# Graph attention on one core: slot copies from two engines, and another order of TensorE's sums

## The edit

A batch of 8 is now issued per engine: SyncE issues slots 0 to 7 of a half, ScalarE slots 8 to 15, each with its own semaphore, and each loads its registers before it waits. ScalarE's copies stand in its stream after the rescale factor and at the end of the group's body. The gathers are counted by 2 semaphores instead of 4, so GpSimd waits for block k-2 to have landed before it issues block k (before: k-4). It waits for the two copy semaphores where it waited for one. TensorE makes all sums of a group's first half ahead of the next targets, slot targets and turned scores.

```diff
-READY = 4
+READY = 2
...
+            s_copied = [ssem(f"slots_copied{b}") for b in range(2)]
+
+            def slot_batch(h, b, engine):
+                n = 2 * h + b
+                if n >= READY:
+                    _, ready = nc.values_load_multi_w_load_instructions(
+                        ready_row[:, n * READY:(n + 1) * READY], engines=[engine], min_val=16 * BLK, max_val=16 * BLK * -(-NB_TILES // READY))
+                else:
+                    ready = [16 * BLK] * (n + 1)
+                _, places = nc.values_load_multi_w_load_instructions(
+                    place_row[:, n * BATCH:(n + 1) * BATCH], engines=[engine], min_val=0, max_val=RING - 1,
+                    skip_runtime_bounds_check_because="the front masks the places with the ring's length less one")
+                return ready, places
+
+            def slot_copy(eng, h, b, j, place):
+                eng.dma_start(halves[:, h % 3, b * BATCH + j, :], ring[:, ds(place, 1), :].rearrange("p o r -> p (o r)")).then_inc(s_copied[b], 16)
...
@@ SyncE
-                    def copies(h, batches=range(GS // BATCH)):
+                    def copies(h):
+                        ready, places = slot_batch(h, 0, mybir.EngineType.SP)
                         if h >= 3:
                             sp.wait_ge(s["vals"], h - 2)
                         elif h == 2:
                             sp.wait_ge(s["edge_ps"], AHEAD)
...
+                        if h:
+                            sp.wait_ge(s_copied[0], 16 * BATCH * h)
+                        for q, landed in enumerate(ready):
+                            sp.wait_ge(s_g[q], landed)
+                        for j, place in enumerate(places):
+                            slot_copy(sp, h, 0, j, place)
...
@@ GpSimd
                             pool.wait_ge(s_g[k % READY], 16 * BLK * (k // READY))
-                            pool.wait_ge(s["copied"], reuse[i % 8])
+                            pool.wait_ge(s_copied[0], reuse[i % 4 * 2])
+                            pool.wait_ge(s_copied[1], reuse[i % 4 * 2 + 1])
+                        elif k >= READY:
+                            pool.wait_ge(s_g[k % READY], 16 * BLK * (k // READY))
...
@@ TensorE, body
                         spread_drop(g)
-                        sums(g, 0, range(3))
+                        sums(g, 0, range(NB))
                         if nxt:
                             target_parts(g + 1, 1)
                         if second:
                             slot_targets(g + 2)
                         if nxt and (g.n + 1) % CG == 0:
                             turn_edges((g.n + 1) // CG, min(g.n + 3, NG))
-                        sums(g, 0, range(3, NB))
...
@@ ScalarE (its copies(h) is SyncE's with batch 1), start
                         for t in range(2, AHEAD - 2):
                             edge_scores_out(t)
+                        copies(0)
                         turned_out(0)
                         for t in range(AHEAD - 2, AHEAD):
                             edge_scores_out(t)
                         targets_out(g + 1)
+                        copies(1)
+                        copies(2)
...
@@ ScalarE, body
                         exponentials(g)
                         rescale_factor(g)
+                        if 2 * g.n + 3 < 2 * NG:
+                            copies(2 * g.n + 3)
...
                         if second:
                             targets_out(g + 2)
                         if nxt and (g.n + 1) % CG == 0:
                             turned_out((g.n + 1) // CG)
+                        if 2 * g.n + 4 < 2 * NG:
+                            copies(2 * g.n + 4)
...
@@ VectorE, scores
-                        dve.wait_ge(s["copied"], (g.n + 1) * (16 * G))
+                        for b in range(2):
+                            dve.wait_ge(s_copied[b], (g.n + 1) * (16 * BATCH * 2))
```

More of the change, by code:

```diff
@@ L92, in gat_kernel @@
         rows_i = sb("rows_i", [97, NS], i32)
-        block_row, place_row, ready_row, reuse_row = rows_i[0:1, :], rows_i[32:33, :], rows_i[64:65, 0:READY * (NS // BATCH)], rows_i[96:97, 0:NS // BLK]
+        block_row, place_row, ready_row, reuse_row = rows_i[0:1, :], rows_i[32:33, :], rows_i[64:65, 0:READY * (NS // BATCH)], rows_i[96:97, 0:2 * (NS // BLK)]
         flag_row = sb("flag_row", [HEADS, 2, 2, P + 1], f32)
@@ L467, in _ @@
                         V.tensor_scalar(block_1h[:, c0 * P:c1 * P], b5[:, 0:(c1 - c0) * P], pcol[:, 0:1], None, ALU.is_equal).then_inc(s_bout, 1)
-                    link(V.tensor_scalar(ready_base[64:65, :], iota[64:65, 0:TB], -1.0, 512.0, ALU.add, ALU.mult))
+                    link(V.tensor_scalar(ready_base[64:65, :], iota[64:65, 0:TB], -1.0, 1024.0, ALU.add, ALU.mult))
                     ready = ready_row.rearrange("p (b q) -> p b q", q=READY)
@@ L473, in _ @@
                         V.tensor_tensor(ready[:, b0:b1, :], LAG_BANK[n][64:65, BATCH - 1:(c1 - c0) * P:BATCH].unsqueeze(2).broadcast_to((1, b1 - b0, READY)),
-                                        iota[64:65, P + 32:P:-BLK].unsqueeze(1).broadcast_to((1, b1 - b0, READY)), ALU.add).then_inc(s_ready, 1)
+                                        iota[64:65, P + READY * BLK:P:-BLK].unsqueeze(1).broadcast_to((1, b1 - b0, READY)), ALU.add).then_inc(s_ready, 1)
                     dve.wait_ge(s_ready, NQ)
-                    link(V.tensor_scalar(ready_row, ready_row, 5, 7, ALU.logical_shift_right, ALU.logical_shift_left))
+                    link(V.tensor_scalar(ready_row, ready_row, 4, 7, ALU.logical_shift_right, ALU.logical_shift_left))
                     by_chunk = ready_row.rearrange("p (c x) -> p c x", c=TB)
@@ L484, in _ @@
                     link(V.tensor_scalar(place_row, place_row, RING - 1, None, ALU.bitwise_and))
-                    link(V.tensor_scalar(reuse_row, reuse_row, 3, 7, ALU.logical_shift_right, ALU.logical_shift_left))
+                    reuse = reuse_row.rearrange("p (k q) -> p k q", q=2)
+                    link(V.tensor_scalar(reuse[:, :, 0], reuse[:, :, 0], float(BATCH), None, ALU.add))
+                    link(V.tensor_scalar(reuse_row, reuse_row, 4, 7, ALU.logical_shift_right, ALU.logical_shift_left))
+                    link(V.tensor_scalar(reuse[:, :, 1], reuse[:, :, 1], 16.0 * BATCH, None, ALU.max))
                     dve.wait_ge(s_parts, 2)
@@ L561, in lag_rows_out @@
                             S.copy(place_row[:, c0 * P:c1 * P], LAG_BANK[n][32:33, 0:(c1 - c0) * P]).then_inc(s_lag_row, 1)
-                        S.copy(reuse_row, bank[4][96:97, 0:NS // BLK]).then_inc(s_lag_row, 1)
+                        S.copy(reuse_row.rearrange("p (k q) -> p k q", q=2), bank[4][96:97, 0:NS // BLK].unsqueeze(2).broadcast_to((1, NS // BLK, 2))).then_inc(s_lag_row, 1)
                     act.dma_start(wn, w_node).then_inc(s_w, 16)
@@ L716, in gat_kernel @@
         s_again = {g: sem(f"x_again{g}") for g in x_again}
-        s_copied = sem("x_copied_to_out")
+        s_xcopied = sem("x_copied_to_out")
         COPY_AT = [NG - 12 + 2 * n for n in range(ADDED)]
@@ L737, in gat_kernel @@
                      "fcont mfwd mbase mrun cfirst ends_back cols keys keys_t same first_eq last_eq from_first rm1 from_last mx m arg_t arg "
-                     "ex enm drop drop_diag drop_ps carry alpha scaled vals_h vals_ex vals sum_ps added copied").split()
+                     "ex enm drop drop_diag drop_ps carry alpha scaled vals_h vals_ex vals sum_ps added").split()
             s = {n: ssem(n) for n in names}
@@ L837, in start @@
                         for t in range(AHEAD):
-                            if t < 4:
-                                copies(t // 2, [t % 2])
+                            if t in (0, 2):
+                                copies(t // 2)
                             if t + 2 <= AHEAD:
@@ L867, in body @@
                             n = COPY_AT.index(g.n)
-                            sp.dma_start(out_g[n, :, :], x_out[n, :, :]).then_inc(s_copied, 16)
+                            sp.dma_start(out_g[n, :, :], x_out[n, :, :]).then_inc(s_xcopied, 16)
                         if g.n == NG - 3:
@@ L874, in finish @@
                         sp.wait_ge(s["vals"], 2 * g.n)
-                        sp.wait_ge(s["copied"], 16 * NS)
+                        for b in range(2):
+                            sp.wait_ge(s_copied[b], 16 * (NS // 2))
                         for n in range(ADDED + 1, ADDED + 3):
@@ L887, in _ @@
                             i = k - RING // BLK
-                            if i % 8 == 0:
+                            if i % 4 == 0:
                                 _, reuse = nc.values_load_multi_w_load_instructions(
-                                    reuse_row[:, i + 1:i + 9], engines=[mybir.EngineType.Pool], min_val=16 * BATCH, max_val=16 * NS)
+                                    reuse_row[:, 2 * (i + 1):2 * (i + 5)], engines=[mybir.EngineType.Pool], min_val=16 * BATCH, max_val=16 * NS)
```

(19 more changed lines are left out.)

## The program it belongs to

```python
# x: 12500 nodes x 128; src, dst: 200000 edges, sorted by dst; edge_attr: 200000 x 64; 4 heads of 32
h = (relu(layernorm(x)) @ W_node.T).reshape(N, 4, 32)
e = (edge_attr @ W_edge.T).reshape(E, 4, 32)
att = sum(concat([h[src], h[dst], e], -1) * a, -1)
att = where(att > 0, att, 0.2 * att)
m = maximum(segment_max(att, dst), 0.0)
ex = exp(att - m[dst])
denom = segment_sum(ex, dst) + (E - deg)[:, None] * exp(-m)
out = x + segment_sum((ex / denom[dst])[:, :, None] * h[src], dst).reshape(N, 128)
```

## Where the time went without the edit

| what | before |
|---|---|
| time, median of 3 runs | 2161.17 us (2157.61 to 2164.17) |
| the profiled execution | 2160.47 us, span 2158.5 us |
| VectorE (DVE) busy | 1520.6 us, 70% |
| GpSimd (POOL) busy | 1556.1 us, 72% |
| TensorE matmul (PE) busy | 1150.7 us, 53% |
| ScalarE (ACT) busy | 171.4 us, 8% |
| slot copies | 1664, of 66 KB, issued by SyncE |
| mean share of the 16 DMA engines, q1 and q0 | 36.6% and 23.1% |

### One profiled run, no edit

How to read it: one execution, slowest core, us unless ns; L and a number is a source line. 1 busy time by engine, 2 the same in 40 slices (tenths; PEclk the granted TensorE clock), 3 DMA queues, 4 the chain that set the end, 5 groups by cost and what they waited for, 6 DMA issues and landing times. The chain is left out here.

```text
span 2158.5 us, 31212 instructions
## 1 busy us (share of the span) xinstructions
PE 1150.7 (53%) x7326; PEld 938.7 (43%) x7327; DVE 1520.6 (70%) x3585; ACT 171.4 (8%) x484; POOL 1556.1 (72%) x1632
## 2 busy tenths in 40 slices
PE   5554655455455555465555555555555545454542
PEld 5413444344344444353444435444444435344432
DVE  8717777666577776686667667776777767777778
ACT  4400000000000000000000000000000000000002
POOL 6577777777777777777777777777777777777730
PEclk9887777677777777677777777768777777667666
DMA  6576665655556665565666666566656666555544
GB/s 207 145 222 188 175 172 161 166 152 171 163 152 175 171 173 156 163 184 158 176 166 166 171 165 186 164 178 168 173 166 172 175 184 164 143 141 142 145 142 153
DMA packets 341323, 361.05 MB, mean 167 GB/s; under 512 B 58637, under 2 KB 290989, under 8 KB 334871
## 3 DMA queue, kind: packets, MB, share of 16 engines
q1 hardware_dynamic: 289959, 251.35, 36.6%
q0 software_dynamic: 50304, 107.57, 23.1%
q10 hardware_dynamic: 880, 0.13, 0.0%
HBM read 229.63 MB, written 18.57 MB: 115 GB/s over the span
## 5 line engine op out<-in xcount | busy, mean ns | idle before, releaser
L153 POOL DMA_INDIRECT gath<-node_table,src_i x1563 | 1510.7, 967 | 499.1 <-issue 490.2
L972 PEld LDWEIGHTS bank<-vals,onehot 128*128 128x128 f32 x3288 | 711.8, 282 | 22.0
L969 PE MATMUL bank<-block_1h,zero_b 128*128 128x411 bf16 x519 | 244.9, 472 | 892.5 <-DVE acc L1248 509.6
L972 PE MATMUL bank<-vals,onehot 128*128 128x137 f32 x3288 | 710.0, 376 | 0.0
L1248 DVE TENSOR_TENSOR acc<-acc,bank 128x411 f32 x622 | 333.2, 536 | 232.1 <-PE bank L972 117.7
L969 PEld LDWEIGHTS bank<-block_1h,zero_b 128*128 128x128 bf16 x519 | 63.2, 122 | 912.9 <-DVE acc L1248 517.0
L1091 DVE TENSOR_TENSOR onehot<-bank,rel_s 128x2048 f32<-128x2048 f32 x104 | 237.1, 2280 | 0.0
L1209 DVE TENSOR_TENSOR vals<-gath,bank 128x2048 f32<-128x2048 f32 (+1 forms) x103 | 234.3, 2275 | 0.2 <-ACT bank L1040 0.2
L1116 DVE TENSOR_TENSOR zs<-gath,te 128x128 f32<-128x128 f32 x52 | 19.9, 382 | 232.1 <-DMA gath<-gath 232.0
L923 PE MATMUL bank<-eattr,w_eatt 128*32 128x512 f32 x368 | 171.0, 608 | 2.4 <-DMA eattr<-edge_attr_in 1.1
L1097 DVE TENSOR_SCALAR onehot_t<-onehot_t,pcol 128x2048 bf16<-128x2048 bf16 x104 | 80.0, 769 | 49.2 <-DMA onehot_t<-slot_keys 49.0
(11 more groups left out here) (219 smaller groups left out, 1038.7 us busy)
## 6 DMA issues: line engine op xcount, KB each, us to landing
gath<-gath SPq DMA_DIRECT2D x1664, 66.0 KB
onehot_t<-slot_keys SPq DMA_DIRECT2D x104, 512.0 KB
eattr<-edge_attr_in SPq DMA_DIRECT2D x46, 1024.0 KB
gath<-node_table,src_i POOLq DMA_INDIRECT x1563
node_table<-onehot SPq DMA_DIRECT2D x14, 462.0 KB, 4.2
gath<-x_in SPq DMA_DIRECT2D x14, 448.0 KB, 4.9
edge_scores<-edge_out SPq DMA_DIRECT2D x49, 64.0 KB
gath<-edge_attr_in SPq DMA_DIRECT2D x3, 1024.0 KB
```

The lines of the kernel that those rows point to most:

```text
L153: nc.gpsimd.indirect_dma_start(out=ring[:, t % RING, :], out_offset=None, in_=table, in_offset=bass.IndirectOffsetOnAxis(ap=src_i[:, t:t + ...
L969: T.matmul(into[:, 0:SPAN * ACC], zero_b[:, :], block_1h[:, 0:SPAN * ACC], start=True, stop=False)
L972: last = T.matmul(at, onehot[:, a, j, :], weighted(g, a)[:, j, :], start=not wide, stop=j == BATCHES[b][-1])
```

## A guess before measuring

GpSimd's gathers were taken to set the loop's pace, leaving the tail to gain: 2161 - 3.7 (last copies) - 1 (sums) = about 2156 us, up to 5 us more if GpSimd's waits go; range 2145 to 2180.

## Timing with the edit

Run time went up by 2.1%.

The kernel after takes 2206.76 us (2203.81 to 2208.45) against 2160.61 us before on the same chip: a ratio of 1.0213, 95% interval 1.0202 to 1.0224, so 46 us slower. That is far outside the range of the prediction, and on its other side.

The account below looks back on a forecast made before the run.

Parts of the forecast that it names:

- GpSimd's nearer wait, for the block two back, should be met: In GpSimd's gather loop: the wait two blocks back, about 10 us, should already be met when reached.
- GpSimd sets the pace, so quicker copies bring little in the loop: In the loop: 1563 gathers set the pace, so quicker copies remove at best GpSimd's 5.6 us of waits for copies.
- Up to 5 us more if GpSimd's waits for copies go: In the loop: a possible gain of up to 5 us beyond the forecast of about 2156 us.
- the gain that I had forecast for the tail: After the last gather: 3.7 us from the wait for the last copies and perhaps 1 us from the sums.
- the whole wait of 3.7 us for the last copies goes: In the tail: copies split over two engines land by about 2089, so VectorE's 3.7 us wait before the last scores goes.
- TensorE's sums in one piece bring 1 us: In the last groups: sums in one piece take perhaps 1 us from VectorE's waits for TensorE.
- 7 us for 8 copies: In the tail: the time assumed for each engine's 8 copies of the last half.
- ScalarE's blocked stream delays a group by some 3 us: In the loop, strongest opposing case: ScalarE, held in copies, delays exponentials; if the ring fills, 1 us per group, about 2210 us.
- the slack: In the loop: VectorE's 4.7 us of mean wait for copies, said to absorb ScalarE's delay, but not always.

## Afterwards

### Why the prediction was wrong

The prediction was 2156 us, 2145 to 2180, with 0.38 for faster and 0.25 for slower. The time was 2206.76 us.

**The main cause.** Counting the gathers on two semaphores instead of four makes GpSimd, which sets the pace, stand ahead of every 112th gather. There the pitch, from one gather's start to the next, goes from 1.25 us to 3.1 to 7.4 us, 13 times, 38.0 us more in sum, where the kernel before has 0.8 us in the same places. With four semaphores put back and all else kept, the time fell from 2206.76 us (1.0213 of the kernel before) to 2165.07 us (1.0038). With two semaphores, and the wait two blocks back that comes with them, as the only change to the kernel before, the time went from 2156.74 to 2189.68 us. Neither that wait by itself (with four semaphores it left the time at 2156.73 us) nor GpSimd's longer program, with twice the register loads and one more wait per block (it is absent where two semaphores were the only change) does it. The smaller part of the loss is 7.8 us at the first reuse of the ring of 32 tile buffers, told below (10.97 us of idle time where the kernel before had 3.19 us). Two semaphores with a farther wait were not run, and why two semaphores do this stays open.

**GpSimd's nearer wait, for the block two back, should be met.** That was right: added to the kernel before, the wait was never longer than the normal 0.3 us between gathers. It was also the wrong question. The step that failed is that I took the number of semaphores to act through the waits that the kernel writes, and priced it at nothing. Nothing in the trace of before could have told that it acts otherwise. The honest place for it was the width of the range, since all the gathers pass through it.

**GpSimd sets the pace, so quicker copies bring little in the loop.** Right, and in both directions. VectorE's waits for the copies fell by 110 us, and a new wait for the exponentials of 150 us came in its place, and neither moved the time: with four semaphores the new wait was still 152.7 us, and with ScalarE's first batches moved earlier 136.2 us, in a kernel that was 4.7 us faster than the kernel before.

**Up to 5 us more if GpSimd's waits for copies go.** They grew, from 5.6 to 21.3 us. The mechanism was right, and its sign depended on a place in the program that I had not priced. The first reuse of the ring needs ScalarE's first batch, and that stood behind four edge scores in ScalarE's stream, so GpSimd stood 11 us at the 33rd gather (12.6 us with four semaphores). With that batch moved to the head of the stream, and the next one to the old place of the first, the time went from 8 us over the kernel before to 2152.84 us, where the kernel before took 2157.51 us on the same chip. So the rest of the change, with its first batches in time, brings 4.7 us, the size of the gain that I had forecast for the tail. That is a coincidence of size, for as far as one trace of each tells it comes mostly from GpSimd's side: its 3.2 us wait for copies ahead of the 65th gather is gone, while the tail from the last gather on was 83.8 us against 84.6.

**In the tail the whole wait of 3.7 us for the last copies goes, and TensorE's sums in one piece bring 1 us.** The wait went, and the gain did not come: from the last gather to the end it was 84.7 us against 84.6. The timeline of the kernel after, in the tail:

```profile
2117.67 5.09 ACTq L774 DMA_DIRECT2D gath<-gath  x8
...
2122.81 0.28 ACT L1053 ACTIVATE bank<-arg 128x128 f32<-128x128 f32 x1 [20.37 <-DMA gath<-gath]
...
2123.12 2.29 DVE L1243 TENSOR_TENSOR vals<-gath,bank 128x2048 f32<-128x2048 f32 x1 [3.82 <-ACT bank L1053]
...
2140.30 0.38 DVE L1150 TENSOR_TENSOR zs<-gath,te 128x128 f32<-128x128 f32 x1
```

ScalarE stood in front of its 8 copies until their gathers had landed, issued them in 5.1 us, and only then made the exponential, whose argument had been ready since 2112.8 (VectorE's transpose at 2112.49 took 0.31 us). VectorE waited 3.8 us for it. One wait of that size was traded for another. The Trainium skill, "DMA: Bandwidth & Descriptors", section "Anatomy of one DMA — SWDGE (gpsimd) path", says that "any semaphore wait happens on the issuing sequencer before dispatch". The trace agrees: ScalarE did nothing in the 15 us before its copies, from the cast that ended at 2102.5. A small mis-sizing beside it: I took 7 us for 8 copies, from a stretch of 14.1 us for 16, and that stretch held a pause between two batches. Eight copies take 5.1 us.

The 1 us for the sums did not come either. The scores of the last group (L1150) began 22.4 us after the start of the last gather, where it had been 23.3. Those 0.9 us were lost again behind them, in the last sums: from these scores to VectorE's last addition to the accumulator it took 30.2 us against 29.1. That loss went with TensorE's mean granted clock, 0.88 in the last 15 us of this stretch against 0.91 in the kernel before. In the version with four semaphores and earlier first batches, which has the new order too, that clock was 0.90 and the stretch took as long as in the kernel before. So in the last group neither a gain of 1 us from the order of the sums nor a loss by it shows.

**ScalarE's blocked stream delays a group by some 3 us, which the slack absorbs; if it did not, the time would be about 2210 us.** This was the strongest case against, and its 2210 us is close to what was measured. It is not what happened. VectorE's wait for the exponentials came to 149.8 us in 35 pieces, 4.3 us each, and the slack did absorb it in the loop. The time near 2210 came from another cause, so the nearness is an accident.

### What to carry to other kernels

When one engine issues DMAs without a pause and sets the pace, look at the pitch of that stream, instruction by instruction, and sum what exceeds the normal one. Here that sum found the 45 us that were the loss, and the run with four semaphores showed that the 150 us of new waits on VectorE were worth nothing. Don't reduce the number of semaphores that such a stream counts on without measuring that alone. And if copies move to an engine that also does short work, both orders must be looked at: who waits for the first of them at the start, and what short work stands behind them while they wait for their data.

### What the runs showed of the hardware

- GpSimd's indirect DMAs of 128 rows, 1563 of them. With their completions on two semaphores, alternating by blocks of 8, there was a stall ahead of the 130th and of every 112th after it, in all three kernels that had two, whatever else they had. With four semaphores there was none, in all four kernels that had four. The profile puts it down to nothing ("issue"), and no wait of the program stands there. All three with two semaphores also had the wait two blocks back; the one kernel that had this wait with four did not stall.
- The shortest such pitch was 3.04 us, the longest 7.4 us. A gather's last packet ended 2.34 us (median) after the gather's start. In 36 of the 39 stalls of the three kernels no packet of an earlier gather was under way when the next gather started. In the kernels with four semaphores one at least was under way whenever a gather from the 100th to the 1500th started. But GpSimd did not simply wait for the gather in front: in the other three stalls that one still had packets under way (at the 354th gather of the kernel after it ended 1.15 us after the next had started, and the pitch was only 3.09 us). What holds in all 39 is that the last packet of the gather two in front had ended at least 2.11 us earlier, 2.19 us in the median; where that gather was slow, the stall was long (over the 39 stalls the pitch goes with its time at a correlation of 0.95, and with that of the gather in front at 0.67). Packets are put to their gathers here by their order in time, 16 packets of 4224 bytes and 16 of 4 bytes for each gather. I read it as GpSimd letting its queue run nearly empty, which fits these times but is no more than a reading. The Trainium skill, "DMA: Bandwidth & Descriptors", section "SWDGE vs HWDGE vs iDMA", says that GpSimd computes a descriptor pair per DMA operation and appends it to rings in SBUF. No run here shows those rings. That a ring comes round after 112 gathers, and that with four semaphores its space is given back in time, would fit the constant period, but it is only argued. Why two semaphores differ from four stays open, and three or eight weren't tried.
- Copies of 66 KB from SBUF to SBUF were issued at 0.64 us each by SyncE and 0.65 by ScalarE (8 in 5.1 us), and by both at the same time (5.07 and 5.44 us at 2125.8 us of the kernel after), so a second issuing engine nearly doubled the rate.
